# Spreading VectorE's matrix work in a graph convolution and feed-forward kernel, and moving its row stores, reloads and bias

## The edit

- In layer 0 DVE's work on the matrix is cut into tiles: the first two tiles of a round come in the first group, the other two in the second. The sums of a round's four products are added in the round after. PE makes the products at the end of the round instead of behind the second group. The chunks are taken from the first to the last, and their sums are added a round later.
- In both layers, `S_more` is made ahead of the selection of the next S and, in layer 1, ahead of adding the dense block.
- The store of each window's rows to `t2_dram` is issued by SP, in its loop over chunks or ahead of it, instead of by ACT.
- The reload of x into `xs` ahead of layer 1's node steps is issued by ACT, behind the load of the feed-forward weights, instead of by SP, behind the first dense block.
- In layer 1's loop, PE no longer multiplies a row of ones with the bias `fb2` into `ps_dn`; DVE adds a broadcast `fb2b` as it moves `ps_dn` to the accumulator, which ACT's copy did.

```diff
...
+            stored_rows = sp.alloc_register("stored_rows")
+            sp.reg_mov(stored_rows, 0)
+
+            def store_rows():
+                s = within(sp.snap(stored_rows), NW - 1)
+                at = within(sp.snap(s * -P + NW * P), NPAD)
+                sp.wait_ge(o_kept[0], s + 2)
+                sp.dma_start(t2_dram[ds(at, P), :], rows[:, :]).then_inc(t2_stored, 16)
+                sp.reg_mov(stored_rows, s + 1)
...
             for i in range(PIECES):
                 w0, w1 = i * NX // PIECES, (i + 1) * NX // PIECES
                 sp.dma_start(a_dram[:, w0:w1, :], xs[:, w0:w1, :]).then_inc(matrix_stored, 16)
-            for j in range(2, CHUNKS):
-                sp.wait_ge(dense_done, B_IT + j - 1)
-                load_chunk(j)
+            with sp.Fori(0, (CHUNKS - 2) // 2) as k:
+                for b in range(2):
+                    it = within(sp.snap(k * 2 + (B_IT + 1 + b)), M_IT - 2, B_IT + 1)
+                    j = within(sp.snap(k * 2 + (2 + b)), CHUNKS - 1, 2)
+                    sp.wait_ge(dense_done, it)
+                    load_chunk(b, j)
+                    with sp.If(d <= it):
+                        store_rows()
+            sp.wait_ge(dense_done, B_IT + CHUNKS)
+            sp.dma_start(near_src[:, 0:E - FIRST_EDGE].bitcast(i32), src[FIRST_EDGE:E].rearrange("(o n) -> o n", o=1).to_broadcast([P, E - FIRST_EDGE])).then_inc(near_loaded, 16)
+            with sp.Fori(rest, NW) as s:
+                store_rows()
...
             sp.wait_ge(matrix_stored, 16 * PIECES)
             load_block(0)
-            for c, (w0, w1) in enumerate(XCH):
-                wf = min(w1, NW - 1)
-                sp.dma_start(xs[:, X0 + w0:X0 + wf, :], x[w0 * P:wf * P, :].rearrange("(w p) d -> p w d", p=P)).then_inc(x_again, 16)
-            for r0, r1 in PART:
...
                 act.wait_ge(o_done[0], s + 2)
                 act.wait_ge(t2_stored, 16 * (s + 1))
                 nc.scalar.activation(rows[:, :], ps_o[:, 0:D], ACT.Copy).then_inc(o_kept[0], 1)
-                act.wait_ge(o_kept[0], s + 2)
-                at = (NW - s) * P if isinstance(s, int) else within(act.snap(s * -P + NW * P), NPAD)
-                act.dma_start(t2_dram[ds(at, P), :], rows[:, :]).then_inc(t2_stored, 16)
...
                 with act.Else():
                     nc.scalar.activation(xnT[:, :, P:2 * P], ps_h[:, 0:D].rearrange("p (k n) -> p k n", k=KC), ACT.Copy).then_inc(xnT_ready, 1)
-                    keep_ffn(s)
...
-                with act.If((s & 1) < 1):
-                    keep_ffn(s)
-                with act.Else():
+                with act.If((s & 1) > 0):
...
             for to, of in big_loads[3:]:
                 act.dma_start(to, of).then_inc(late_weights, 16)
+            act.wait_ge(dense_done, B_IT + CHUNKS)
+            act.wait_ge(matrix_stored, 16 * PIECES)
+            for c, (w0, w1) in enumerate(XCH):
+                wf = min(w1, NW - 1)
+                act.dma_start(xs[:, X0 + w0:X0 + wf, :], x[w0 * P:wf * P, :].rearrange("(w p) d -> p w d", p=P)).then_inc(x_again, 16)
+            for r0, r1 in PART:
+                act.dma_start(xs[r0:r1, X0 + NW - 1, :], x[(NW - 1) * P + r0:(NW - 1) * P + r1, :]).then_inc(x_again, 16)
...
             def build_tiles(it):
 
-                pe.wait_ge(build_added, it * BPER + 1)
+                pe.wait_ge(build_added, it * BPER + (BPER + 1))
...
                 for q in range(QG):
                     edge_group(l, it, q)
-                    if l == 0 and q == 1 and matrix_work:
-                        first_nodes(it)
                     for piece in steps[q] if steps else ():
                         piece(s)
+                    if l == 0 and q == QG - 1 and matrix_work:
+                        first_nodes(it)
...
-            def down_part(window, c0, c1):
-
-                if c0 == 0:
+            def down_part(window, c0, c1, bias=True):
+
+                if c0 == 0 and bias:
                     nc.tensor.matmul(ps_dn[:, 0:D], ones[0:1, :], fb2r, start=True, stop=False)
                 for c in range(c0, c1):
-                    last = nc.tensor.matmul(ps_dn[:, 0:D], hT[:, c, window * P:(window + 1) * P], fw2s[:, c, :], start=False, stop=(c == HC - 1))
+                    last = nc.tensor.matmul(ps_dn[:, 0:D], hT[:, c, window * P:(window + 1) * P], fw2s[:, c, :], start=(c == 0 and not bias), stop=(c == HC - 1))
                 if c1 == HC:
                     last.then_inc(down_done, 1)
 
             def down(window):
-                down_part(window, 0, HC)
+                down_part(window, 0, HC, False)
...
+            def matrix_tiles(it, q, adds):
+
+                pair = range(q * BPER // 2, (q + 1) * BPER // 2)
+                with dve.If(it < B_IT):
+                    now = within(dve.snap(it), B_IT - 1, 1)
+                    for t in pair:
+                        hot_tile(now, t)
+                        if adds:
+                            add_tile(now, t)
+                if adds:
+                    with dve.Else():
+                        with dve.If(it < B_IT + 1):
+                            for t in pair:
+                                add_tile(within(dve.snap(it), B_IT, B_IT), t)
+                        if q == 1:
+                            with dve.If(it < M_IT):
+                                copy_chunk(within(dve.snap(it), M_IT - 1, B_IT))
+
+            def edge_round(l, it, steps, matrix=None):
 
                 for q in range(QG):
                     v = within(dve.value_load(wtab[0:1, ds(it * -QG + (GOFF + (NIT - 1) * QG + q), 1)]), 1 << SBITS)
...
                     if l == 1 and q == 0:
                         add_last(l, p0 - 1)
                     else:
-                        if q == 0:
+                        if l == 0 and q == 1:
                             dve.wait_ge(dense_added, it + 2)
                         add_last(l, p0)
                     dve.sem_inc(group_used[l], 1)
+                    dve.reg_mov(pend, slot)
+                    if matrix == "adds" and q == 0:
+                        with dve.If(it > B_IT):
+                            add_chunk(it, p0 + 2)
+                    with dve.If(e0 < e1):
+
+                        V.tensor_scalar(dmore[:, :], dstc[:, ds(tile, TG)], float(P), None, ALU.add).then_inc(shifted[l], 1)
+                        dve.wait_ge(shifted[l], e0 + 1)
+                        select(more_ready[l], S_more[:, :, :], dmore, tile)
+
                     select_ahead(l, it, q)
                     if l == 1 and q == 0:
                         add_block(p0)
-                    dve.reg_mov(pend, slot)
                     if steps and q == 0:
+                        if l == 0:
+                            dve.wait_ge(dense_added, it + 2)
                         dve.wait_ge(acc_step[l], p0 + 2)
                         dve.sem_inc(window_ready[l], 1)
-                    with dve.If(e0 < e1):
-
-                        V.tensor_scalar(dmore[:, :], dstc[:, ds(tile, TG)], float(P), None, ALU.add).then_inc(shifted[l], 1)
-                        dve.wait_ge(shifted[l], e0 + 1)
-                        select(more_ready[l], S_more[:, :, :], dmore, tile)
-
-                    if l == 0 and q == 0 and matrix_work:
-                        with dve.If(it < B_IT):
-                            hot_tiles(within(dve.snap(it), B_IT - 1, 1))
-                        with dve.Else():
-                            with dve.If(it < M_IT):
-                                copy_chunk(within(dve.snap(it), M_IT - 1, B_IT))
                     if steps:
                         steps[q]()
+                    if matrix and q < 2:
+                        matrix_tiles(it, q, matrix == "adds")
                     dve.reg_mov(extras, e1)
                     with dve.If(e0 < e1):
+                        if l == 0 and q == 0:
+                            dve.wait_ge(dense_added, it + 2)
                         add_last(l, p0 + 1)
                         dve.reg_mov(pend, slot - 1)
...
-                    if l == 0 and q == QG - 1 and matrix_work:
-                        with dve.If(it < B_IT):
-                            add_tiles(within(dve.snap(it), B_IT - 1, 1))
-                        with dve.Else():
-                            with dve.If(it < M_IT):
-                                add_chunk(within(dve.snap(it), M_IT - 1, B_IT), within(dve.snap(e1 + it * PER[l] + (QG + 1)), MOST))
...
+                with dve.If((s & 1) > 0):
+                    keep_ffn(s)
+
+            def keep_step(s):
+
+                with dve.If((s & 1) < 1):
+                    keep_ffn(s)
+
+            def keep_ffn(s):
+
+                slot = within(dve.snap(s * -1 + (NW - 1 + A0 + SKEW)), NACC - 1)
+                dve.wait_ge(down_done, s + 2)
+                V.tensor_tensor(flat(acc[:, ds(slot, 1), :]), ps_dn[:, 0:D], fb2b, op=ALU.add).then_inc(down_kept, 1)
...
```

(120 more changed lines are left out.)

## The computation

```python
def _gcn(x, W, b, src, dst, w, n):
    h = x @ W
    agg = jax.ops.segment_sum(w[:, None] * h[src], dst, num_segments=n)
    return agg + b
...
    h = _gcn(f1, W1, b1, src, dst, values, N)
    root1 = f1[root_idx[batch]]
    x = _leaky(jnp.concatenate([h, root1], axis=1))
    x = _gcn(x, W2, b2, src, dst, values, N)
    x = _leaky(x)
    x = jnp.concatenate([x, root2], axis=1)
    return _leaky(x @ Wl + bl)
...
    h = jax.nn.gelu(jnp.einsum('bkd,dh->bkh', sel, w1) + b1)
    y = jnp.einsum('bkh,hd->bkd', h, w2) + b2
    y = y * w_sel[..., None]
...
x = x + gnn(_layernorm(x))
x = x + ffn(_layernorm(x))
```

## Where the time went without the edit

| what | value |
|---|---|
| median of three runs | 2127.42 us |
| the profiled execution, and its span | 2136.31 us, 2134.5 us |
| busy share of the span | PE 79%, DVE 55%, POOL 57%, ACT 17% |
| from 200 to 400 us (layer 0, matrix building) | PE 153.80, DVE 125.65, POOL 136.08, ACT 20.30 of 200 us |
| from 1600 to 1800 us (layer 1) | PE 170.57, DVE 104.71, POOL 113.03, ACT 43.71 of 200 us |
| chain that ended last | PE 47%, DVE 20%, issue 16%, DVEq 15% |
| granted TensorE clock, the whole span | 0.922 |
| a load of 640 KB of x into `xs` | 15.2 us from issue to landing (median of 6) |
| most moved in one of 40 slices | 254 GB/s (the first) |

### Profiler output for the unedited kernel

The page is one execution under the profiler, slowest core; times in us unless marked ns, Lnnn a source line. Parts: engine busy times, 40 slices in busy tenths (PEclk is TensorE's granted clock), DMA queues, the critical chain, the costliest instruction groups (busy, mean ns, idle before and its releaser), DMA issues.

```text
span 2134.5 us, 40077 instructions
## 1 busy us (share of the span) xinstructions
PE 1689.8 (79%) x7053; PEld 1346.1 (63%) x7054; DVE 1183.3 (55%) x4251; ACT 372.2 (17%) x930; POOL 1211.0 (57%) x1280
## 2 busy tenths in 40 slices
PE   1477777777878788977778878888888888888888
PEld 1355566665666667856567666666676676666666
DVE  8665656655666644535555454444555555454557
ACT  5500011000111101110112211111221222222231
POOL 4566667666777777746754545444554565555300
PEclk9898899989998999989999999888999999999987
DMA  8533333333333374464422323222232332333203
GB/s 254 165 90 93 90 101 105 102 93 96 111 108 107 114 256 146 151 222 134 122 84 76 94 75 89 73 72 69 79 96 76 93 100 87 88 86 89 66 1 121
DMA packets 120804, 227.96 MB, mean 107 GB/s; under 512 B 25944, under 2 KB 79640, under 8 KB 120126
## 3 DMA queue, kind: packets, MB, share of 16 engines
q0 software_dynamic: 59808, 163.13, 26.5%
q1 hardware_dynamic: 49548, 54.19, 7.9%
q10 hardware_dynamic: 11410, 10.26, 1.5%
HBM read 201.30 MB, written 26.19 MB: 107 GB/s over the span
## 4 chain that ended last, share of the span: by engine, by line
PE 47%; DVE 20%; issue 16%; DVEq 15%; ACT 1%; DMA 1%; ACTq 0%; POOL 0%
PE ps_agg L757 18%; PE ps_dn L956 9%; PE ps_up L967 7%; DVE S L1254 4%; DVEq L1311 2%; DVEq L1335 2%; DVE S_more L1254 2%; PE ps_agg L824 2%; DVEq L1254 2%; PE ps_up L805 2%; PE ps_o L1000 2%; PE ps_dn L954 2%; DVE acc L1262 1%; DVEq L1356 1%; DVE acc L1271 1%
## 5 line engine op out<-in xcount | busy, mean ns | idle before, releaser
L466 POOL DMA_INDIRECT ring<-conv_rows,idx x612 | 586.9, 959 | 472.6 <-DVEq L1348 319.2
L466 POOL DMA_INDIRECT ring<-normed_rows,idx x600 | 577.1, 962 | 264.8 <-issue 165.3
L757 PE MATMUL ps_agg<-ring,S 128*128 (+1 forms) x2496 | 610.3, 390 | 124.4 <-DVEq L1422 43.0
L757 PEld LDWEIGHTS ps_agg<-ring,S 128*128 128x128 f32 x2496 | 476.9, 195 | 213.6 <-issue 150.8
L1262 DVE TENSOR_TENSOR acc<-acc,ps_agg x406 | 170.7, 420 | 533.0 <-PE ps_agg L757 394.8
L757 PE MATMUL ps_agg<-ring,S_more 128*128 (+1 forms) x736 | 255.6, 508 | 253.1 <-DVE S_more L1254 129.8
L757 PEld LDWEIGHTS ps_agg<-ring,S_more 128*128 128x128 f32 x736 | 176.5, 251 | 318.1 <-issue 287.5
L1254 DVE TENSOR_SCALAR S<-iota,dstc,wc 128x128 f32<-128x128 int16 x1264 | 352.4, 363 | 3.8 <-issue 3.8
L956 PE MATMUL ps_dn<-fw2s,hT 128*128 128x256 f32 x848 | 217.5, 412 | 0.0
L956 PEld LDWEIGHTS ps_dn<-fw2s,hT 128*128 128x128 f32 x848 | 168.7, 205 | 43.0 <-issue 19.8
L967 PE MATMUL ps_up<-xnT,fw1s 128*128 128x256 f32 x800 | 189.2, 391 | 7.4 <-ACT hT L609 7.4
(11 more groups left out here) (270 smaller groups left out, 1506.3 us busy)
## 6 DMA issues: line engine op xcount, KB each, us to landing
ring<-conv_rows,idx POOLq DMA_INDIRECT x612
ring<-normed_rows,idx POOLq DMA_INDIRECT x600
blocks<-first_matrix SPq DMA_DIRECT2D x52, 128.0 KB
blocks<-conv_rows SPq DMA_DIRECT2D x52, 128.0 KB
first_matrix<-xs SPq DMA_DIRECT2D x5, 1280.0 KB
conv_rows<-rows ACTq DMA_DIRECT2D x49, 128.0 KB
blocks<-normed_rows SPq DMA_DIRECT2D x9, 640.0 KB, 4.9
xs<-in_x SPq DMA_DIRECT2D x6, 640.0 KB, 15.2
```

The source lines that it names most:

```text
L466: pool.indirect_dma_start(out=ring[:, slot * TG + t, :], out_offset=None, in_=rows_of, in_offset=bass.IndirectOffsetOnAxis(ap=at, axis=0)) ...
L757: last = nc.tensor.matmul(to, select[:, t, :], moving, start=(t == 0), stop=(t == TG - 1))
```

## On the chip

The kernel now needs 5.0% less time.

The changed kernel takes 2019.75 us (median of 8 runs, 2014.45 to 2024.84) against 2125.08 us before (8 runs): the ratio is 0.9496, interval 0.948 to 0.9513. The forecast was 2067 us; the time lies inside its range, and the gain of 105 us is 1.8 times the 60 us that were forecast.

A forecast was written before the change was run, and what follows sets the result against it. The prediction took DVE to set the pace in layer 0's building rounds and mostly PE in layer 1. It summed 2127 - 25 (layer 0) - 30 (bias) + 8 (DVE's additions) - 13 (S_more) = 2067 us, range 2010 to 2125.

The forecast's parts named there:

- Layer 0's gain: Layer 0's building rounds: DVE's matrix work overlaps PE's products at window borders, saving 25 us of PE's 70 us.
- S_more made ahead of four selections: Layer 1: saves perhaps 1 us at each of 21 waits totalling 62.8 us, less in the first group: 13 us.
- The bias: Layer 1: dropping 49 bias products saves 30 us of PE's time; DVE's additions take 21 us, charged at 8 us.
- Stores and loads "taken as nothing": Stores and loads that move between queues, at a place outside the chains read, were counted as costing nothing.
- the strongest way to a slower time: Exposed x reload and row stores, 25 us each, no matrix gain, bias gain eaten: about 2150 us; slower had chance 0.10.

## Afterwards

### Why the prediction was right on the side and short on the size

The main cause of the measured outcome is the order in which VectorE makes the second one-hot matrix, S_more, in layer 1. A round takes three groups of edges; a group that runs over a window's border needs an extra product, and TensorE can't start that before it has S_more. With the old order alone put back, in layer 1 only, the kernel took 2101.46 instead of 2019.75 us: the order holds about 78 of the 107 us by the ratios (72 with the bias left on TensorE). The forecast gave it 13 us.

The total came nearer than its terms. Layer 0's gain, forecast at 25 us, came out at about 6 us for all that the change does outside layer 1's order and bias; that miss and the one on the order have opposite signs, and that is luck.

**The step that failed: "S_more made ahead of four selections saves perhaps 1 us at each of the 21 waits ... 13 us".** The microsecond at a wait was right for the second group of a round: TensorE's gap ahead of the extra product went from about 3.7 to 2.66 us. Two things were left out.
- The clock. After a gap of 3.7 to 3.8 us TensorE's next eight instructions took mostly 3.78 us, against 1.99 us at the full clock, and the sixteen behind them were often slow too. The granted clock of layer 1's rounds was 0.94 before and 0.97 after; with the order put back it was 0.93. Filling the wait with four products of no use, with the order still put back, brought the clock to 0.98 and 41 us back, 35 of them as faster products. The forecast could have suspected this from the chain of before: in layer 0 it took 3.23 and 3.47 us as the products' own time, where eight such instructions take 1.73 us at places of layer 1's chain.
- The first group. The forecast counted on less than 1 us at each wait there. TensorE's gaps of about 1.8 us ahead of the first group's extra products went away altogether: 19.8 us in rounds 7 to 50 before, none after, and 19.6 us again with the old order put back. The third group gained nothing between the kernels before and after (26.8 and 26.9 us), but it has 32.4 us with the old order put back.

That TensorE's clock falls in a wait that comes back all through a loop is what the Trainium skill tells under "TensorE: Matmul & The Clock Gate", section "HAM oscillation — how this bites in real kernels": there each wait for a DMA is paid for again by a cold start of the next products. The trace agrees for the gaps of about 3.7 us, with VectorE as what is waited for and 3.78 against 1.99 us for the products behind it; behind the gaps of 2.66 us it shows the same in 5 of 16 places only.

**The bias, forecast at 30 us of TensorE's time less 8 us for VectorE: right.** With the bias back on TensorE and the copy back on ScalarE the kernel took 2047.95 us, 29 us more by the ratios; with the order put back as well, the bias was worth 23 us. The products that came back are 31.3 us of busy time in 44 rounds. VectorE's 44 additions there take 18.3 us and TensorE waits 10.8 us for eight of them.

**Layer 0's spread, forecast at 25 us as overlap of VectorE's work with TensorE's products: the trace agrees with the mechanism, but the total was wrong.** The rounds that build the matrix took 618.3 instead of 652.4 us, 34 us less, and in them VectorE's waits for the edge products fell from 120.9 to 86.0 us. Whether the spread or the earlier S_more of layer 0 did it wasn't tried apart. But 8 us were lost in the two rounds ahead of them and 14 us in the ten behind (7 to 14 us in four more profiles with the same layer 0). With S_more's old order in layer 1 and the bias both put back, all that remained of the change was a ratio of 0.9971, 6 us. The first loss is seen in the trace. VectorE now waits ahead of round 1 until ScalarE has cleared the dense matrix; before, it did so at that round's end. VectorE's waits after, 74.8 to 121.7 us:

```profile
DVE acc L1284 <- ACT xs L564: 17.1, 1, 17.1
```

No such wait stands in the same rounds of the kernel before. The second loss has its place but not its proof: in the ten rounds that multiply the matrix with the rows in chunks, VectorE's waits for the chunk's products rose from 14.1 to 29.8 us, and ScalarE waits 49.1 us for the window signal (1.5 us before), which VectorE now gives only once the chunk's sum is added; another of ScalarE's waits there, for TensorE's transposes, fell from 91.6 to 38.6 us. Whether the row stores, which share SyncE's queue with the chunk loads there, have a part in the 14 us wasn't tried.

**Stores and loads "taken as nothing", and 25 us for each of them as the strongest way to a slower time: right for the reload, open for the stores.** The reload of x was issued by ScalarE from 941.5 to 970.4 us, about when layer 1 began, but the first node step that needs it came at 1023.4 us, and VectorE shows no wait for it; layer 1's first seven rounds took 93.8 us against 100.7, and 101.6 us with the order and the bias put back. So the reload wasn't exposed. The row stores weren't moved back alone in any run. The 6 us left are a sum of gains and losses, so they bound no single part; a loss by the stores could be within the 14 us above.

### What to carry to other kernels

Price a wait of TensorE with the products behind it, not by its length: look at how long the same group takes after the wait and elsewhere. If it takes twice as long behind the wait, shortening the wait can return more than was cut: here, with the order put right, TensorE stood idle 35 us less in the 44 rounds, and the same products took another 34 us less. When an engine feeds another, put what the other one waits for first, and the work for later rounds behind it; where the wait can't be cut, products of no use in it can hold the clock, as here, where they made the kernel with the old order put back 41 us faster.

### What the runs showed that was not expected

- The same gap did not always have the same price. Of the changed kernel's 16 gaps of 2.61 to 2.75 us in the second group, 5 were followed by eight slow instructions (3.29 to 3.67 us) and 11 by eight at the full clock (1.99 us). Of the 16 gaps of 3.75 to 3.80 us with the old order put back, 15 were followed by slow ones, and behind 14 of these gaps the sixteen products' instructions that came next were slower as well (4.22 to 4.78 against 3.62 us).
- A kernel that did 31.8 us more of TensorE work in its loop, as filler in the waits, was 41 us faster than the same kernel without it.
- Total time in a kind of wait was a poor guide. Between the kernels before and after, the waits for S_more in rounds 7 to 50 of layer 1 fell by 10 us only, from 79.4 to 69.4 us, and these rounds by 91 us. The third group's 27 us had changed hands: before, they counted as waits for VectorE's additions. All idle time ahead of the extra products fell by 37 us.
